# The expert outputs added in 128 partitions of 25 tokens, and an early K and V made among the first maxima

## The chip, the cores and the metric

The kernel runs on one core of a Trainium2 chip. The metric is the device time of one execution in microseconds (us). The engines are TensorE (PE, its weight loads PEld), VectorE (DVE), ScalarE (ACT), GpSimd (POOL) and SyncE (SP), which mostly issues DMAs; ACT and POOL issue some too.

## The reference, cut to what matters

```python
# x: (32, 100, 128), ctx: (32, 1444, 64); 16 heads of 8; 8 experts of width 352, 2 per token
def xattn(x, z, Wq, Wkv, Wo):                      # x after a layernorm
    Q = (x @ Wq.T).reshape(B, xN, 16, 8)
    K, V = split((z @ Wkv.T).reshape(B, zN, 2, 16, 8))
    attn = softmax(einsum('bqhd,bkhd->bhqk', Q, K) * SCALE)
    return einsum('bhqk,bkhd->bqhd', attn, V).reshape(B, xN, 128) @ Wo.T
def ffn(h, wqkv, w1, w2):                          # h after a layernorm
    logits = ...                                   # 8 per token, a small attention over the experts
    top2, idx = top_k(logits, 2); scores = softmax(top2)
    # for each token and each of its two experts: silu(a) * g @ w2[e].T, times its score, summed
x = x + tanh(g_xattn) * xattn(layernorm(x), ctx)
x = x + tanh(g_ffn) * ffn(layernorm(x))
```

## The kernel before, in words

There are 32 elements of 100 query tokens (`B`, `NQ`) with 1444 keys each. The kernel has three stages.

**Attention.** For each element the row maxima of the scores are found first: 39 matmuls (`make_scores`, L1342, 13 row tiles by 3 column chunks) into three PSUM banks used in turn (banks 4 to 6), each followed by a `TENSOR_REDUCE` on DVE (`take_max`, L981). `join_max` and `part_max` turn the maxima into two rows that SP puts into `q_stack` (`max_rows`, L520). Then the scores are made anew with the keys on the partitions (`scores`, L1441), exponentiated on ACT (`exps`, L795) and multiplied with V (`product`, L1455). K of an element is made in two halves (`make_k`, L1320; copied out by ACT in `take_k` L712 and `high_k` L721; split by POOL in `part_k`), V likewise (`make_v` L1331, `take_v` L734 and L737). The order of all this small work is written out by hand: `schedule()` puts each use ("k", "v", "s" for a maximum's matmul, "m", ...) into a place of the loop over elements `i` and key tiles `m`; `FIRST` is the list that is done before the loop. `lay_out()` walks that list and gives every use the next one of the three banks, or the next two for "k" and "v"; `BEFORE` holds whose banks a use must see freed. In `FIRST` all 39 maxima of element 0 come before `("k", 1, 0)`, `("k", 1, 1)`; after them four maxima of element 1, then `("v", 0, 0)`, `("v", 0, 1)`, then nine more maxima of element 1. The loop begins with `scores(0, 0)`, which waits for the stacked K and Q and for the maxima's rows of element 0.

The token rows lie in `xs`, 100 partitions (the tokens of an element) by 32 x 128 values. `add_y(b)` adds the attention's result into `xs` (L1022), and the second layernorm and the routing of groups of four elements read it.

**Experts.** Each token's normalized row is scattered to DRAM in the order of its experts (`put_rows`, POOL L602). SP loads w1 during the last element (L536) and w2 after it (L539), writes some zero rows (L542, L467), and then loads 57 tiles of 128 rows (`load_tile`, L557, four slots in turn). Each tile goes through `turn_x`, w1, silu, product, transpose and w2 on PE (L1493, L1507, L1527, L1518), ACT (L858, L871, L876, L878) and DVE (`take_dest` L1271 and L1272, L1281, L1286), and POOL scatters its result into `y_d` in DRAM (`put_tile`, L602): row `n * TOK + token` for a token's n-th expert. `take_dest(s)` waits for the scatter of tile s - 4.

**Last stage.** When all scatters have landed, SP issues 16 loads (L564) of `y_d` into `y_in`, eight chunks of four elements for each of the two experts; DVE adds each into `xs` (L1298, 16 additions of 100 x 512), and SP writes each chunk to `out` (L569, 8 DMAs):

```python
for c in range(NCH):
    for n in (0, 1):
        sp.dma_start(y_in[n][:, c * CB * D:(c + 1) * CB * D].rearrange("q (b d) -> q b d", b=CB),
                     y_d[n * TOK + c * CT:n * TOK + (c + 1) * CT].rearrange("(b q) d -> q b d", b=CB)) \
            .then_inc(y_back[c], DMA)
```

A partition holds one token of each element there, so a chunk is 100 x 4 pieces of 128 floats (512 bytes) in DRAM.

Of the kernel before, what the change touches and what calls it, by code (L numbers as in the profile page):

```python
# [64 lines left out]
CB = 4  # L65
CT = CB * NQ
NCH = B // CB
FT = [(0, 128), (128, 128), (256, 96)]
# [28 lines left out]
def schedule():  # L97
# [79 lines left out]
FIRST = [("k", 0, 0), ("k", 0, 1), ("x", 0, 0), ("q", 0, 0)] + [("s", 0, n) for n in range(SM)] + [("m", 0, 0)] \  # L177
    + [("k", 1, 0), ("k", 1, 1)] + [("s", 1, n) for n in range(4)] + [("v", 0, 0), ("v", 0, 1)] \
    + [("s", 1, n) for n in range(4, AHEAD)]
# [46 lines left out]
def build(nc, x, ctx_t, g_x, g_f, wq_t, wk_t, wv_t, wo_t, wr_t, w1_t, w2_t,  # L226
          ident, head_mask, pick_num, pick_den, rank, pack, out):
    with ExitStack() as stack:
# [7 lines left out]
        xs = sb("xs", [NQ, B * D])  # L236
# [72 lines left out]
        y_in = [k_flat[0:NQ, n * B * D:(n + 1) * B * D] for n in (0, 1)]  # L309
# [106 lines left out]
        y_back = [sem(f"y_back{n}") for n in range(NCH)]  # L416
# [59 lines left out]
        def _(sp):  # L476
# [5 lines left out]
            def load_x(first, last, done):  # L482
                sp.dma_start(xs[:, first * D:last * D].rearrange("q (b d) -> q b d", d=D),
                             x[first:last].rearrange("b q d -> q b d")).then_inc(done, DMA)
# [36 lines left out]

            sp.wait_ge(zeroed, 3)
# [5 lines left out]
            for i in range(B - 1):  # L528
                if i + 2 < B:
                    sp.wait_ge(v_made, (i + 1) * 2)  # L530
                    load_ctx(i + 2)
                stacks(i + 1)
                max_rows(i + 1)

# [5 lines left out]

            sp.wait_ge(zeros_ready, 2)
# [17 lines left out]
            tiles(load_tile)  # L559
            for slot in range(SLOTS):  # L560
                sp.wait_ge(t_y_out[slot], len(range(slot, TILES, SLOTS)) * DMA)
            for c in range(NCH):
                for n in (0, 1):
                    sp.dma_start(y_in[n][:, c * CB * D:(c + 1) * CB * D].rearrange("q (b d) -> q b d", b=CB),  # L564
                                 y_d[n * TOK + c * CT:n * TOK + (c + 1) * CT].rearrange("(b q) d -> q b d", b=CB)) \
                        .then_inc(y_back[c], DMA)
            for c in range(NCH):
                sp.wait_ge(added, 2 * c + 2)
                sp.dma_start(out[c * CB:(c + 1) * CB].rearrange("b q d -> q b d"),  # L569
                             xs[:, c * CB * D:(c + 1) * CB * D].rearrange("q (b d) -> q b d", b=CB)) \  # L570
                    .then_inc(out_done, DMA)
            sp.wait_ge(out_done, NCH * DMA)

# [99 lines left out]
        def _(act):  # L673
# [207 lines left out]
            tiles(act_tile, lag=1)  # L881


        @block.vector
        def _(dve):
# [56 lines left out]
            def norm_chunk(c):  # L942
                after()
                if c >= 2:
                    dve.wait_ge(xn_turned, c - 1)
                for t in range(CB):
                    b = c * CB + t
                    ins = dve.tensor_scalar(xn[:, c % 2, t * D:(t + 1) * D], xs[:, b * D:(b + 1) * D],
                                            mean[:, b:b + 1], rstd[:, b:b + 1], ALU.subtract, ALU.mult)
                ins.then_inc(xn_ready, 1)  # L950
# [14 lines left out]
            def statistics(b):  # L965
                dve.bn_stats(stats[:, bass.ds(b * 6, 6)], xs[:, bass.ds(b * D, D)]).then_inc(stats_ready, 1)  # L966
# [51 lines left out]
            def add_y(b):  # L1018

                dve.wait_ge(y_made, b + 1)  # L1020
                row = xs[:, b * D:(b + 1) * D]
# [6 lines left out]
            def second_norm(g, n):  # L1028
# [37 lines left out]
                elif n == 11:  # L1066
# [3 lines left out]
                    for j, b in enumerate(group):  # L1070
                        row = xs[:, b * D:(b + 1) * D].unsqueeze(1).to_broadcast([NQ, 2, D])
# [219 lines left out]

            for c in range(NCH):
                dve.wait_ge(y_back[c], 2 * DMA)
                for n in (0, 1):
                    at_ = slice(c * CB * D, (c + 1) * CB * D)
                    if n:
                        dve.wait_ge(added, 2 * c + 1)
                    dve.tensor_tensor(xs[:, at_], xs[:, at_], y_in[n][:, at_], ALU.add).then_inc(added, 1)  # L1298
# [299 lines left out]
```

## Time and profile before

| | |
|---|---|
| median of 3 runs | 1381.6 us (1378.6 to 1382.71) |
| the profiled execution | 1376.86 us |
| its span, first to last instruction | 1375.1 us |
| PE, DVE, ACT, POOL busy | 90%, 72%, 62%, 41% of the span |
| mean granted TensorE clock | 0.977 of full speed |
| bytes moved by DMA | 113.74 MB, mean 83 GB/s |

The span is the profiled execution's, so a sum of changes is made against 1376.86 us and then carried to the median. Busy shares are means over the three stages, which have different limits; the first 70 us and the last 30 us are best read by themselves.

### The profile page before, as it was taken

The numbers are of one execution on the slowest core, as the hardware profiler recorded it, in microseconds if no ns is written. First come the engines' busy times: TensorE is split into PE (matmuls) and PEld (weight loads), VectorE is DVE, ScalarE is ACT, GpSimd is POOL, SyncE is SP. The second block draws the span as 40 slices with busy tenths as digits, with TensorE's granted clock in tenths as the row PEclk, the third lists the DMA queues.
The fourth block names the chain that finished last, engine by engine and source line by source line (L and its number), as shares of the span: only waits on it lengthen the run. The fifth ranks groups of instructions, "written<-read, shape, count | busy, mean of one in ns | idle before, by whom it ended". The sixth has DMA issues, their size and how long they took to land.

```text
span 1375.1 us, 33660 instructions
## 1 busy us (share of the span) xinstructions
PE 1241.9 (90%) x12768; PEld 742.6 (54%) x12768; DVE 987.7 (72%) x2295; ACT 855.7 (62%) x1453; POOL 558.9 (41%) x560
## 2 busy tenths in 40 slices
PE   5899899999999999999999999999999999389990
PEld 1255555555555555555555555555555556267880
DVE  5687777777778777877787787878787875534443
ACT  1267666766766676767776676667677767245550
POOL 6325433432643354335433543364336420424440
PEclk9999999999999999999999999999999999789995
DMA  5766556666666666665666566656666755312215
GB/s 105 94 77 82 71 65 76 82 81 82 94 82 82 82 92 83 80 77 82 88 78 82 77 90 78 82 77 90 77 85 86 96 69 120 91 50 59 59 54 151
DMA packets 95149, 113.74 MB, mean 83 GB/s; under 512 B 38240, under 2 KB 64480, under 8 KB 94862
## 3 DMA queue, kind: packets, MB, share of 16 engines
q1 hardware_dynamic: 89070, 104.03, 54.7%
q0 software_dynamic: 4896, 7.09, 2.4%
q8 instruction: 104, 1.70, 0.6%
q14 instruction: 55, 0.45, 0.2%
q10 hardware_dynamic: 1024, 0.46, 0.1%
HBM read 25.57 MB, written 9.77 MB: 26 GB/s over the span
## 4 chain that ended last, share of the span: by engine, by line
PE 70%; DVE 17%; issue 5%; ACT 3%; DMA 2%; SPq 1%; POOL 1%; ACTq 0%; POOLq 0%; DVEq 0%
PE ps L1455 18%; PE ps L1342 16%; PE ps L1441 16%; DVE maxes L981 12%; PE ps L1507 5%; PE ps L1331 4%; PE ps L1320 4%; PE ps L1518 3%; PE ps L1527 1%; SPq L564 1%; ACT probs L795 1%; DVE stats L966 1%; DVE xs L1022 1%; PE ps L1363 1%; PE ps L1376 0%
## 5 line engine op out<-in xcount | busy, mean ns | idle before, releaser
L981 DVE TENSOR_REDUCE maxes<-ps 128x1 f32<-128x482 f32 (+3 forms) x1248 | 752.5, 649 | 204.9 <-PE ps L1342 199.2
L795 ACT ACTIVATE probs<-ps 128x800 f32<-128x800 f32 (+1 forms) x768 | 616.5, 839 | 211.0 <-PE ps L1441 206.7
L1342 PE MATMUL ps<-k_hi,q_block 128*128 128x482 bf16 (+3 forms) x1248 | 413.0, 381 | 38.3 <-DVE maxes L981 15.7
L1441 PE MATMUL ps<-q_stack,k_stack 98*128 98x200 bf16 (+1 forms) x3072 | 359.1, 250 | 4.5 <-issue 3.4
L1455 PE MATMUL ps<-probs,v_ones 128*32 128x200 f32 x6144 | 344.3, 340 | 4.0 <-issue 3.9
L1441 PEld LDWEIGHTS ps<-q_stack,k_stack 98*128 98x128 bf16 (+1 forms) x3072 | 269.1, 101 | 99.0 <-issue 47.0
L626 POOL TENSOR_TENSOR k_mid<-k_full,k_hi 128x361 bf16<-128x361 f32 x128 | 112.4, 878 | 421.8 <-ACT k_hi L721 421.8
L1455 PEld LDWEIGHTS ps<-probs,v_ones 128*32 128x32 f32 x6144 | 160.7, 109 | 149.9 <-issue 76.6
L1342 PEld LDWEIGHTS ps<-k_hi,q_block 128*128 128x128 bf16 (+1 forms) x1248 | 110.0, 98 | 203.7 <-DVE maxes L981 95.9
L631 POOL TENSOR_TENSOR k_lo<-k_rest,k_mid 128x361 bf16<-128x361 f32 x128 | 112.8, 881 | 10.0
L628 POOL TENSOR_TENSOR k_rest<-k_full,k_hi 128x361 f32<-128x361 f32 x128 | 112.7, 880 | 0.0
L615 POOL TENSOR_TENSOR q_block<-q_part,hmask 128x1600 bf16<-128x1600 bf16 x32 | 91.8, 2870 | 43.8 <-ACT q_full L701 22.4
L712 ACT ACTIVATE k_full<-ps 128x361 f32<-128x361 f32 (+1 forms) x86 | 50.9, 618 | 85.1 <-PE ps L1320 85.1
L602 POOL DMA_INDIRECT sorted_rows<-choice,place x64 | 64.0, 1001 | 90.0 <-DVE place L1183 73.1
L734 ACT ACTIVATE v_ones<-ps 128x256 f32<-128x256 f32 (+1 forms) x128 | 50.1, 434 | 72.4 <-PE ps L1331 72.4
L602 POOL DMA_INDIRECT expert_out<-v_ones,t_dest x57 | 54.7, 959 | 90.5 <-DVE v_ones L1286 87.3
L1507 PE MATMUL ps<-k_stack,v_ones 128*128 x228 | 78.8, 469 | 0.0
L1320 PE MATMUL ps<-ctx,wk 64*128 64x361 f32 x256 | 58.9, 535 | 14.0 <-DMA wq<-in_wq_t 7.6
L1331 PE MATMUL ps<-wv,ctx 64*128 64x128 f32 (+1 forms) x768 | 61.7, 292 | 7.8 <-DVE maxes L981 5.0
L1331 PEld LDWEIGHTS ps<-wv,ctx 64*128 64x128 f32 (+1 forms) x768 | 48.7, 184 | 29.5 <-DVE maxes L981 26.0
L1281 DVE TENSOR_TENSOR v_ones<-v_ones,ps 128x352 f32<-128x352 f32 x57 | 29.7, 521 | 38.4 <-ACT v_ones L871 38.4
L1518 PEld LDWEIGHTS ps<-k_stack,v_ones 128*128 128x128 f32 x342 | 46.6, 191 | 14.9 <-issue 4.1
(140 smaller groups left out, 796.4 us busy)
## 6 DMA issues: line engine op xcount, KB each, us to landing
k_stack<-k_hi SPq DMA_DIRECT2D x96, 361.0 KB, 8.7
k_stack<-k_mid SPq DMA_DIRECT2D x64, 361.0 KB, 14.8
ctx<-in_ctx_t SPq DMA_DIRECT2D x64, 180.5 KB, 3.5
k_stack<-k_lo SPq DMA_DIRECT2D x32, 361.0 KB, 17.7
q_stack<-q_part SPq DMA_DIRECT2D x384, 12.5 KB
v_ones<-sorted_rows SPq DMA_DIRECT2D x57, 65.0 KB
k_stack<-expert_out SPq DMA_DIRECT2D x16, 200.0 KB
k_stack<-in_w_t SPq DMA_DIRECT2D x1, 2816.0 KB, 9.3
```

The lines of the kernel that those rows point to most:

```text
L602: pool.indirect_dma_start(dst, bass.IndirectOffsetOnAxis(ap=where, axis=0), src, None) \
L626: pool.tensor_tensor(k_mid[:, par, of], k_full[:, of], k_hi[:, par, of], ALU.subtract) \
L628: pool.tensor_tensor(k_rest[:, of], k_full[:, of], k_hi[:, par, of], ALU.subtract) \
L631: pool.tensor_tensor(k_lo[:, par, of], k_rest[:, of], k_mid[:, par, of], ALU.subtract) \
L795: act.activation(probs[0:r, u % 4, :].rearrange("p (a n) -> p a n", a=2), ps[0:r, 2 * (u % 2):2 * (u % 2) + 2, 0:CT], ACT.Exp).then_inc(ex ...
L981: dve.tensor_reduce(maxes[0:r, b % 2, t, c:c + 1], ps[0:r, BANKS["s", b, n][0], 0:CH[c]], AX.X, ALU.max).then_inc(sm_taken, 1)
L1320: mm = pe.matmul(ps[:, banks[h], 0:QUARTER], wk[half, :], ctx[half, b % 2, c * QUARTER:(c + 1) * QUARTER], start=True, stop=True)
L1331: mm = pe.matmul(ps[0:r, banks[h], at_:at_ + D], ctx[rows, b % 2, t * 128:t * 128 + r], wv[rows, :], start=True, stop=True)
L1342: pe.matmul(ps[0:r, BANKS["s", b, n][0], 0:CH[c]], rows, k_hi[:, b % 2, CO[c]:CO[c] + CH[c]], start=True, stop=True).then_inc(sm_made, 1)
L1441: mm = pe.matmul(ps[0:r, 2 * (u % 2) + n // 2, (n % 2) * PW:(n % 2 + 1) * PW], k_stack[0:KROWS, i % 2, hp, at_:at_ + r], q_stack[0:KROWS, ...
L1455: mm = pe.matmul(ps[32 * n:32 * n + 32, OB, half * PW:(half + 1) * PW], v_ones[:, i % 2, t, 4 * half + n, :], probs[:, u % 4, n * PW:(n + ...
L1507: mm = pe.matmul(ps[:, 2 * par + n, 0:F], t_x[:, par, :], w1[:, bass.ds(e * (2 * F) + n * F, F)], start=True, stop=True)
```

## The change

Two things. First, K of element 1 and V of element 0 are made earlier in `FIRST`: after the maxima 20, 24, 28 and 32 of element 0 instead of behind all of them. Second, the last stage has another layout: partition q holds the 25 successive tokens 25q to 25q + 24 of the 3200 (`TP` = 25). For that, x after attention is written to DRAM (`x_d`) in chunks of four elements during the attention loop (`keep_x`, 8 DMAs on SP), read back into `xs` in the new layout during the expert tiles (behind the tile loads 8, 20, 32 and 44), and the expert outputs are loaded in four parts of 8, 7, 6 and 4 tokens (`PARTS`), those of the first expert on SP's queue and those of the second on ACT's. DVE makes 8 additions instead of 16, and 4 DMAs write the output. `xs` has 128 partitions now, of which the attention uses `xs[0:NQ]`, as before.

```diff
+TP = B * NQ // 128
+PARTS = [(0, 8), (8, 15), (15, 21), (21, 25)]
...
-FIRST = [("k", 0, 0), ("k", 0, 1), ("x", 0, 0), ("q", 0, 0)] + [("s", 0, n) for n in range(SM)] + [("m", 0, 0)] \
-    + [("k", 1, 0), ("k", 1, 1)] + [("s", 1, n) for n in range(4)] + [("v", 0, 0), ("v", 0, 1)] \
-    + [("s", 1, n) for n in range(4, AHEAD)]
+ASIDE = {20: ("k", 1, 0), 24: ("k", 1, 1), 28: ("v", 0, 0), 32: ("v", 0, 1)}
+FIRST = [("k", 0, 0), ("k", 0, 1), ("x", 0, 0), ("q", 0, 0)] \
+    + [use for n in range(SM) for use in [("s", 0, n)] + ([ASIDE[n]] if n in ASIDE else [])] \
+    + [("m", 0, 0)] + [("s", 1, n) for n in range(AHEAD)]
...
-        xs = sb("xs", [NQ, B * D])
+        xs = sb("xs", [128, B * D])
...
-        y_in = [k_flat[0:NQ, n * B * D:(n + 1) * B * D] for n in (0, 1)]
+        x_d = nc.dram_tensor("after_attention", [TOK, D], F32).ap()
+        y_in = [k_flat[:, n * TP * D:(n + 1) * TP * D] for n in (0, 1)]
+
+        def by_part(rows, p):
+
+            a, z = PARTS[p]
+            return rows.rearrange("(q t) d -> q t d", q=128)[:, a:z, :]
+
+        def part_of(tile, p):
+            a, z = PARTS[p]
+            return tile[:, a * D:z * D]
+
+        def in_rows(tile, p):
+            return part_of(tile, p).rearrange("q (t d) -> q t d", d=D)
...
+            def keep_x(c):
+                sp.wait_ge(y_added, (c + 1) * CB)
+                sp.dma_start(x_d[c * CT:(c + 1) * CT].rearrange("(b q) d -> q b d", b=CB),
+                             xs[0:NQ, c * CB * D:(c + 1) * CB * D].rearrange("q (b d) -> q b d", b=CB)) \
+                    .then_inc(x_out, DMA)
...
                 stacks(i + 1)
                 max_rows(i + 1)
+                if i % CB == 0 and i >= CB:
+                    keep_x(i // CB - 1)
...
+            keep_x(NCH - 1)
             sp.wait_ge(zeros_ready, 2)
...
-            tiles(load_tile)
+            def load_part(s, turn, slot):
+                load_tile(s, turn, slot)
+                if s % 12 == 8 and s < 12 * len(PARTS):
+                    sp.wait_ge(x_out, NCH * DMA)
+                    sp.dma_start(in_rows(xs, s // 12), by_part(x_d, s // 12)).then_inc(x_back, DMA)
+
+            tiles(load_part)
             for slot in range(SLOTS):
                 sp.wait_ge(t_y_out[slot], len(range(slot, TILES, SLOTS)) * DMA)
-            for c in range(NCH):
-                for n in (0, 1):
-                    sp.dma_start(y_in[n][:, c * CB * D:(c + 1) * CB * D].rearrange("q (b d) -> q b d", b=CB),
-                                 y_d[n * TOK + c * CT:n * TOK + (c + 1) * CT].rearrange("(b q) d -> q b d", b=CB)) \
-                        .then_inc(y_back[c], DMA)
-            for c in range(NCH):
-                sp.wait_ge(added, 2 * c + 2)
-                sp.dma_start(out[c * CB:(c + 1) * CB].rearrange("b q d -> q b d"),
-                             xs[:, c * CB * D:(c + 1) * CB * D].rearrange("q (b d) -> q b d", b=CB)) \
-                    .then_inc(out_done, DMA)
-            sp.wait_ge(out_done, NCH * DMA)
+            for p in range(len(PARTS)):
+                sp.dma_start(in_rows(y_in[0], p), by_part(y_d[0:TOK], p)).then_inc(y_back[p], DMA)
+            sp.wait_ge(x_back, len(PARTS) * DMA)
+            for p in range(len(PARTS)):
+                sp.wait_ge(added, 2 * p + 2)
+                sp.dma_start(by_part(out.rearrange("b q d -> (b q) d"), p), in_rows(xs, p)).then_inc(out_done, DMA)
+            sp.wait_ge(out_done, len(PARTS) * DMA)
...
             tiles(act_tile, lag=1)
+            for slot in range(SLOTS):
+                act.wait_ge(t_y_out[slot], len(range(slot, TILES, SLOTS)) * DMA)
+            for p in range(len(PARTS)):
+                act.dma_start(in_rows(y_in[1], p), by_part(y_d[TOK:2 * TOK], p)).then_inc(y_back[p], DMA)
...
-            for c in range(NCH):
-                dve.wait_ge(y_back[c], 2 * DMA)
+            dve.wait_ge(x_back, len(PARTS) * DMA)
+            for p in range(len(PARTS)):
+                dve.wait_ge(y_back[p], 2 * DMA)
+                x_part = part_of(xs, p)
                 for n in (0, 1):
-                    at_ = slice(c * CB * D, (c + 1) * CB * D)
                     if n:
-                        dve.wait_ge(added, 2 * c + 1)
-                    dve.tensor_tensor(xs[:, at_], xs[:, at_], y_in[n][:, at_], ALU.add).then_inc(added, 1)
+                        dve.wait_ge(added, 2 * p + 1)
+                    dve.tensor_tensor(x_part, x_part, part_of(y_in[n], p), ALU.add).then_inc(added, 1)
```

## Rows read from the trace of the kernel before

**Rows 1.** The page: the span in 40 equal slices.

```profile
PE   5899899999999999999999999999999999389990
GB/s 105 94 77 82 71 65 76 82 81 82 94 82 82 82 92 83 80 77 82 88 78 82 77 90 78 82 77 90 77 85 86 96 69 120 91 50 59 59 54 151
```

**Rows 2.** The last stage in order of time: start us, us, engine, what.

```profile
1348.32 14.47 SPq L564 DMA_DIRECT2D k_stack<-expert_out  x16
1352.54 1.42 DVE L1298 TENSOR_TENSOR xs<-xs,k_stack 100x512 f32<-100x512 f32 x2 [6.74 <-DMA k_stack<-expert_out]
...
1362.84 7.89 SPq L569 DMA_DIRECT2D out<-xs  x8
...
1367.26 1.42 DVE L1298 TENSOR_TENSOR xs<-xs,k_stack 100x512 f32<-100x512 f32 x2 [0.55 <-DMA k_stack<-expert_out]
```

**Rows 3.** Windows: w1's load, w2's load, the last stage; DMA share and GB/s last.

```profile
1156.00:1160.00 4.00, 4.00 (x58) 2.70 (x62) 1.28 (x7) 2.53 (x6) 0.00 (x0) 1.00 1.03 445
...
1178.00:1180.00 2.00, 1.74 (x35) 1.08 (x34) 1.14 (x8) 1.10 (x4) 0.00 (x0) 1.00 0.95 274
...
1356.00:1360.00 4.00, 0.00 (x0) 0.00 (x0) 2.53 (x5) 0.00 (x0) 0.00 (x0) 0.50 0.73 193
```

**Rows 4.** DMA issues: what, count, KB each, median us from issue to landing.

```profile
k_stack<-in_w_t SPq DMA_DIRECT2D x1, 2816.0 KB, 9.3
...
sorted_rows<-k_stack SPq DMA_DIRECT2D x1, 520.0 KB, 4.1
...
sorted_rows<-k_stack SPq DMA_DIRECT2D x4, 65.0 KB, 2.2
```

**Rows 5.** Groups of DVE by form: the additions, and the tiles' products.

```profile
L1298 DVE TENSOR_TENSOR xs<-xs,k_stack 100x512 f32<-100x512 f32 x16 | 11.1, 691 | 11.8 <-DMA k_stack<-expert_out 11.5
...
L1281 DVE TENSOR_TENSOR v_ones<-v_ones,ps 128x352 f32<-128x352 f32 x57 | 29.7, 521 | 38.4 <-ACT v_ones L871 38.4
```

**Rows 6.** SP's waits: line, waited for: us in total, times, longest.

```profile
SPq L479 <- PE ps L1331: 95.9, 30, 10.4
...
SPq L542 <- POOL k_stack L662: 11.5, 1, 11.5
...
SPq L228 <- DMA out<-xs: 3.9, 1, 3.9
```

**Rows 7.** The start in order of time, maxima of element 0 to the loop.

```profile
30.56 14.79 DVE L981 TENSOR_REDUCE maxes<-ps 128x1 f32<-128x482 f32 x26
...
46.45 0.28 DVE L1000 TENSOR_TENSOR max_row<-ps,max_row 13x128 bf16<-13x128 f32 x1
...
47.71 0.78 ACT L712 ACTIVATE k_full<-ps 128x722 f32<-128x722 f32 x1 [26.76 <-PE ps L1320]
...
48.62 1.57 PE L1320 MATMUL ps<-ctx,wk 64*128 64x361 f32 x4 [1.02 <-ACT k_full L712]
...
52.55 2.35 DVE L981 TENSOR_REDUCE maxes<-ps 128x1 f32<-128x482 f32 x4 [5.82 <-PE ps L1342]
...
57.19 1.65 PE L1331 MATMUL ps<-wv,ctx 64*128 64x128 f32 x12 [1.05 <-ACT v_ones L734]
...
59.39 0.66 DVE L981 TENSOR_REDUCE maxes<-ps 128x1 f32<-128x482 f32 x1 [4.49 <-PE ps L1342]
...
59.92 3.97 PE L1342 MATMUL ps<-k_hi,q_block 128*128 128x480 bf16 x8 [0.56 <-ACT v_ones L737]
...
60.53 4.62 DVE L981 TENSOR_REDUCE maxes<-ps 128x1 f32<-128x480 f32 x8 [0.48 <-PE ps L1342]
...
63.73 0.51 PE L1441 MATMUL ps<-q_stack,k_stack 98*128 98x200 bf16 x4
```

**Rows 8.** The expert tiles: DVE's waits, then one late scatter in time order.

```profile
DVE t_gate L1271 <- DMA expert_out<-v_ones,t_dest: 32.2, 47, 2.3
...
1267.99 0.15 DVE L1271 COPY t_gate<-v_ones 128x1 f32<-128x1 f32 x1 [2.33 <-DMA expert_out<-v_ones,t_dest]
...
1269.30 0.93 PE L1518 MATMUL ps<-k_stack,v_ones 128*128 x6 [0.38 <-DVE v_ones L1286]
```

More of the change, by code:

```diff
@@ L415, in build @@
         t_y_out = [sem(f"t_y_out{n}") for n in range(SLOTS)]
-        y_back = [sem(f"y_back{n}") for n in range(NCH)]
+        x_out = sem("x_out")
+        x_back = sem("x_back")
+        y_back = [sem(f"y_back{n}") for n in range(len(PARTS))]
         added = sem("added")
@@ L482, in load_x @@
             def load_x(first, last, done):
-                sp.dma_start(xs[:, first * D:last * D].rearrange("q (b d) -> q b d", d=D),
+                sp.dma_start(xs[0:NQ, first * D:last * D].rearrange("q (b d) -> q b d", d=D),
                              x[first:last].rearrange("b q d -> q b d")).then_inc(done, DMA)
@@ L947, in norm_chunk @@
                     b = c * CB + t
-                    ins = dve.tensor_scalar(xn[:, c % 2, t * D:(t + 1) * D], xs[:, b * D:(b + 1) * D],
+                    ins = dve.tensor_scalar(xn[:, c % 2, t * D:(t + 1) * D], xs[0:NQ, b * D:(b + 1) * D],
                                             mean[:, b:b + 1], rstd[:, b:b + 1], ALU.subtract, ALU.mult)
@@ L965, in statistics @@
             def statistics(b):
-                dve.bn_stats(stats[:, bass.ds(b * 6, 6)], xs[:, bass.ds(b * D, D)]).then_inc(stats_ready, 1)
+                dve.bn_stats(stats[:, bass.ds(b * 6, 6)], xs[0:NQ, bass.ds(b * D, D)]).then_inc(stats_ready, 1)
             dve.wait_ge(x_in[0], DMA)
@@ L1020, in add_y @@
                 dve.wait_ge(y_made, b + 1)
-                row = xs[:, b * D:(b + 1) * D]
+                row = xs[0:NQ, b * D:(b + 1) * D]
                 dve.scalar_tensor_tensor(row, ps[0:NQ, BANKS["y", b, 0][0], 0:D], g_tanh[:, 0:1], row, ALU.mult,
@@ L1070, in second_norm @@
                     for j, b in enumerate(group):
-                        row = xs[:, b * D:(b + 1) * D].unsqueeze(1).to_broadcast([NQ, 2, D])
+                        row = xs[0:NQ, b * D:(b + 1) * D].unsqueeze(1).to_broadcast([NQ, 2, D])
                         dve.tensor_scalar(choice[:, par, j, :, 0:D], row, ln[:, 1, j:j + 1], ln[:, 7, j:j + 1],
```

## The prediction

> **What bounds the kernel now.** I began with the page's 40 slices [rows 1]: PE is busy nine tenths or more in nearly all of them, but not in the first two (0 to 69 us) and not in the last, where the DMA moves most per second. The change touches just these two places, and work on the attention's own loop or on the tiles would be hidden or paid by PE. So I read the two ends in order of time.
>
> The end [rows 2]: when the last scatter has landed, SP issues 16 loads without a pause, 14.47 us; DVE's additions come in pairs of 1.42 us, each waiting for its loads; the 8 output DMAs are issued only behind all loads, and the last pair of additions starts at 1367.26. From the first load's issue to the span's end it is 1375.1 - 1348.32 = 26.8 us, and the additions are only 16 x 0.691 = 11.1 us of it [rows 3]. What sets the stage is the stream of loads: 193 GB/s with the DMA engines 0.73 busy in the window shown, against 445 GB/s for w1 and 274 for w2 [rows 4].
>
> The start [rows 5]: 26 maxima of element 0 run on DVE without a gap, 14.79 us or 0.57 each; then DVE is idle for 5.82 us (K of element 1), 4.49 and 0.48 us (V of element 0). PE makes K in 1.57 us and V in 1.65 and then waits for ACT's copies. These gaps are on the path, because the loop's first scores follow the last of these maxima.
>
> **The last stage, step by step.** A partition now reads 8, 7, 6 or 4 tokens that lie together in DRAM, up to 4096 bytes, where a piece was 512 bytes. No row has pieces of 4 KB, so I bound the rate: w2 in pieces of 512 bytes ran at 274 GB/s, w1 in rows of 22.5 KB at 445 [rows 4]. Over 16 engines that is 29.9 and 18.4 ns per 512 bytes, so a piece costs about 11.5 ns beside its bytes; 4 KB then take 8 x 18.4 + 11.5 = 159 ns, an estimate of 413 GB/s, and 2 KB one of 385. I take these, nearer to w1, since a piece's own cost is paid once in eight.
> The Trainium skill (DMA: Bandwidth & Descriptors, Specifications) sets a limit of some 358 GB/s per core on the DRAM side; w1's window at 445 [rows 4] goes against it, and by it the stage would be about 1 us longer.
>
> - First part: 8 x 512 bytes x 128 x 2 = 1.05 MB at 413 is 2.54 us. What a load takes beside its bytes: w1 landed in 9.3 us [rows 6], of which 2.88 MB / 445 is 6.5, leaving 2.8; before, the first pair (0.41 MB at 193, 2.1 us) let DVE start 4.2 us after the first issue, leaving 2.1. I take 2.5: DVE starts 5.0 us after the first issue.
> - Additions: 352 elements took 521 ns and 512 took 691 [rows 3], so 1.06 ns an element and 0.147 us each. 1024, 896, 768 and 512 elements are 1.23, 1.10, 0.96 and 0.69 us; twice each, with 0.02 between, 8.1 us (8.6 by 691 ns per 512). The later parts arrive 2.2, 1.9 and 1.3 us apart, sooner than the additions take (2.5, 2.2, 2.0), and the first part's output (0.52 MB, 1.3 us) uses up what is left over. So additions, not loads, set this stretch.
> - Last output: 0.26 MB at 385 is 0.7 us; a 65 KB write landed in 2.2 us [rows 6], 2.0 beside its bytes. With 0.2 for the output ahead of it and 0.1 for the issue: 3.0. SP ended its issues at 1370.73, waited 3.9 us [rows 7] and left 0.5 to the span's end; that 0.5 stays.
> - Sum: 5.0 + 8.1 + 3.0 + 0.5 = 16.6 us instead of 26.8: **10.2 us less**. With 445 GB/s and 2.1 it would be about 11 less. Half the loads are issued by ACT, which has nothing left to do then; eight issues in two queues are not the limit.
>
> **x through DRAM.** Eight writes of 200 KB on SP, one about 1 us to issue (7.89 for eight [rows 2]). Seven stand behind an element's maxima rows and ahead of the next context load; the value they wait for was added some five key tiles earlier, so they don't wait, and SP waits there for V anyway, 3.2 us a time (95.9 over 30 [rows 7]). Without that cover each costs the next context load 1 us, still ahead of its K. The eighth waits for the last `add_y`, ahead of the zero rows, for which SP waits 11.5 us [rows 7]. Cost 0. The four reads (0.52 MB and less, 1.3 us of the engines) stand behind tile loads, which run three tiles ahead. What they can make late is a scatter: DVE waits for one in most tiles, 32.2 us over 47 [rows 8], and behind it for silu, 38.4 over 57 [rows 3], so about 0.7 us more of lateness is free. One scatter that kept DVE 2.33 us cost PE 0.38 [rows 8]. Four such would be 1.5 us, none 0; I take **+0.3**, nearer to none, since a read holds the engines for only 1.3 us.
>
> **The early K and V.** Gone: 5.82 + 4.49 + 0.48 = 10.8 us of idle DVE [rows 5]. What comes instead: a K or V takes two of the three banks, so while it is made only one maximum can be reduced. PE begins it some 0.15 us after the second of the two maxima ahead is reduced (ACT's copy ended at 48.49, K began at 48.62 [rows 5]); DVE has one maximum left, 0.57. Then PE needs 1.57 for K, and 0.61 pass from a maximum's matmul to its reduction (59.92 to 60.53): idle 0.15 + 1.57 + 0.61 - 0.57 = 1.76. One maximum on, the next one's bank is held until ACT has copied: 0.05 + 0.78 + 0.13 = 0.96 behind K, less 0.57: 0.39. For V 1.84, and PE waited 1.08 (58.84 to 59.92), less 0.57: 0.51. Two of 2.15 and two of 2.35 make 9.0. **1.8 us less.** The bounds: if only PE's time counts beyond the overlapped maximum, about 1.05 each, 6.6 us less; if nothing overlaps (K's 1.57, 0.96, 0.61), 3.1 each, 1.7 more.
> Late next would be the maxima's rows of element 0, 9 us later: row at 46.73 + 9.0 = 55.7, issued by 57.3, landed by 59.5 at 2.2 us [rows 6], while the loop's first scores, at 63.73 now, come at 61.9. There are 2.4 us left. POOL's and ACT's part of K comes sooner than before. `xs[0:NQ]` costs nothing: the same shapes.
>
> **Sum.** -10.2 - 1.8 + 0.3 = -11.7: the profiled execution's 1376.86 us becomes 1365.2. The median shown, 1381.6, is 4.7 above that execution; carried to it the forecast is **1370 us**. A difference under 0.3% (4 us) is about what a measurement of this kernel can't tell from no change.
>
> **Rivals.**
> - The pieces stay at 512 bytes, eight to a partition. Then all 4.92 MB go at 274: 18 us from about 1349.6, with the last output behind the last additions near 1371: 4.2 less at the end, -5.7 in all, 1376. For it: no row shows a two-dimensional piece taken as one. Against: both sides lie together byte for byte.
> The Trainium skill (DMA: Bandwidth & Descriptors, Why a DMA increments its semaphore by 16 and not by 1) says that a descriptor moves one contiguous run of the last dimension, and that is 512 bytes as the views are written.
> - The rate stays near 193, because something in DRAM sets it: no gain at the end, -1.5, 1380. Against: the steady 0.73 of the engines in this stage, and 0.95 for w2's pieces of the same size [rows 4], point to engines unused rather than to DRAM.
> The same section says that a DMA runs on the largest number of engines up to 16 that divides its outer dimension, 10 for 100 partitions and 16 for 128; a busy share well under 1 agrees with it.
> - The start loses: nothing overlaps, +1.7 instead of -1.8: 1373.5.
> - The other side, slower: a read of x holds up scatters and tile loads, so that PE stops. It decides from (11.7 + 4) / 4 = 4 us for each read; then 1386. For it: DVE waits for scatters already. Against: 2.33 us of lateness cost 0.38.
>
> **How the numbers follow.** Forecast 0.62, with its own range of 1367 to 1373; 512-byte pieces 0.12; unchanged rate 0.09; start loses 0.13; slower 0.04. The range 1365 to 1377 holds the forecast with the start's better bound, the lost start and the small pieces, 0.87, some of it lost at the edges. Faster by over 0.3%: 0.62 + 0.13 and three quarters of 0.12, 0.84; within: the rest of that and 0.09, 0.12; slower 0.04.
>
> **What the profile after would show.** Right: four pairs of additions of 1024 to 512 elements without waits between them, 8 us, the first some 5 us behind the first issue; over 350 GB/s there; 16 to 17 us from the first load to the end; a gap of DVE of about 2 us at each K or V, four in all, and the loop's first scores near 62 us; tiles at their old pace. Wrong: DVE waiting for each part; a rate under 300; the first scores later than 63.7; PE idle behind scatters near tiles 8, 20, 32 and 44. The forecast falls if the loads don't become faster or if the tiles lose more than 4 us.

## The result, and the profile after

For reading the prediction: five of its group numbers don't agree with the printed ones. Where it says rows 3, 4, 5, 6 and 7, the numbers are in the printed groups 5, 3, 7, 4 and 6; its rows 1, 2 and 8 are as printed. From here on a group is named by its printed number.

The changed kernel takes 1369.73 us in the median of 4 runs (1366.94 to 1371.39), the kernel before 1382.15 (1378.6 to 1385.01): a ratio of 0.9909, 95% interval 0.988 to 0.9939, so 12 us less. The profiled execution took 1368.62 us with a span of 1366.8, 8.3 us less than the span before. A second set on another occasion gave 0.9905 (0.9875 to 0.9935).

The whole span of the changed kernel in 40 slices, as in [rows 1]:

```profile
PE   5799999999999999999999999999999999569994
...
GB/s 105 100 80 82 70 55 82 87 82 82 93 90 82 81 82 97 74 73 72 98 80 81 74 99 81 80 73 103 74 85 85 102 70 142 90 64 73 67 68 166
```

The last slice still belongs to the DMA, but it is shared with PE now: the tiles reach into it, and the stage behind them is shorter. That stage in order of time (start us, us, engine, what), against [rows 2]:

```profile
1351.45 2.03 SPq L596 DMA_DIRECT2D k_stack<-expert_out  x4
1351.46 2.28 ACTq L914 DMA_DIRECT2D k_stack<-expert_out  x4
1356.56 7.81 DVE L1332 TENSOR_TENSOR xs<-xs,k_stack 128x1024 f32<-128x1024 f32 x8 [7.62 <-DMA k_stack<-expert_out]
1359.12 5.61 SPq L600 DMA_DIRECT2D out<-xs  x4
```

From the first load to the end it is 1366.8 - 1351.45 = 15.35 us instead of 26.8. DVE waits once, 5.1 us behind the first issue, and then adds for 7.81 us without a gap. Three windows of this stage; the last columns are the granted clock, the DMA engines' share and GB/s:

```profile
1355.00:1357.00 2.00, 0.00 (x0) 0.00 (x0) 0.45 (x1) 0.00 (x0) 0.00 (x0) 0.50 1.02 414
1357.00:1359.00 2.00, 0.00 (x0) 0.00 (x0) 1.97 (x3) 0.00 (x0) 0.00 (x0) 0.50 1.03 415
...
1361.00:1363.00 2.00, 0.00 (x0) 0.00 (x0) 1.97 (x4) 0.00 (x0) 0.00 (x0) 0.50 1.03 416
```

Here 415 GB/s stand where [rows 3] had 193, and the engines' share is full, not 0.73. The two columns belong together: DVE is busy all the time, and so are the DMA engines.

The start in order of time, against [rows 7]; in brackets the idle time ahead of an instruction and who ended it:

```profile
34.70 1.57 PE L1354 MATMUL ps<-ctx,wk 64*128 64x361 f32 x4 [0.59 <-DVE maxes L1014]
...
36.82 0.66 DVE L1014 TENSOR_REDUCE maxes<-ps 128x1 f32<-128x482 f32 x1 [1.66 <-PE ps L1376]
...
37.81 1.79 DVE L1014 TENSOR_REDUCE maxes<-ps 128x1 f32<-128x482 f32 x3 [0.33 <-PE ps L1376]
...
50.42 0.66 DVE L1014 TENSOR_REDUCE maxes<-ps 128x1 f32<-128x482 f32 x1 [1.79 <-PE ps L1376]
...
51.50 2.91 DVE L1014 TENSOR_REDUCE maxes<-ps 128x1 f32<-128x482 f32 x5 [0.42 <-PE ps L1376]
...
54.45 0.20 DVE L1022 TENSOR_REDUCE neg_max<-maxes 128x13 f32<-128x39 f32 x1
...
61.72 0.51 PE L1475 MATMUL ps<-q_stack,k_stack 98*128 98x200 bf16 x4
```

Each K or V leaves DVE two gaps, a long one (1.66 to 1.79) and a short one (0.27 to 0.42), together 8.34 us. The loop's first scores begin at 61.72 instead of 63.73.

SP's waits, as in [rows 6]:

```profile
SPq L497 <- PE ps L1365: 80.8, 29, 3.5
...
SPq L569 <- POOL k_stack L691: 6.8, 1, 6.8
...
SPq L542 <- DVE xs L1055: 4.3, 1, 4.3
```

The wait for V has become shorter by about what the writes of x take (80.8 instead of 95.9), and the last write waits 4.3 us for `add_y`, out of the 11.5 that SP waited for the zero rows: both are hidden.

From these traces the pair of profiled executions comes out so, each number a difference of two starts:

| stretch | before | after | difference |
|---|---|---|---|
| start to the maxima's rows of element 1 | 89.11 | 86.81 | -2.3 |
| from there to the rows of element 31 (the loop) | 1058.5 | 1062.1 | +3.6 |
| from there to the last stage's first load | 200.7 | 202.6 | +1.9 |
| last stage | 26.8 | 15.35 | -11.4 |

The two ends gave 13.7 us, and 5.4 were lost between them in this pair. The question for the experiments is what the last stage owes to which part of its new layout, and whether the middle's loss belongs to the change.

### The profile page after: what moved, and what is told of

Same layout as the page of the kernel before. It is cut to its first block, busy times and chain, and to the rows that moved or that the text cites. A ratio compares the mean times of both kernels' runs of the same rounds, so it can differ in the third digit from the quotient of the medians.

```text
span 1366.8 us, 33655 instructions
## 1 busy us (share of the span) xinstructions
PE 1244.3 (91%) x12768; PEld 744.7 (54%) x12768; DVE 984.7 (72%) x2287; ACT 855.7 (63%) x1452; POOL 558.3 (41%) x560
## 4 chain that ended last, share of the span: by engine, by line
PE 70%; DVE 18%; issue 5%; ACT 3%; DMA 2%; POOL 1%; ACTq 0%; SPq 0%; POOLq 0%; DVEq 0%
PE ps L1489 18%; PE ps L1376 17%; PE ps L1475 16%; DVE maxes L1014 12%; PE ps L1365 4%; PE ps L1541 4%; PE ps L1354 4%; PE ps L1552 2%; PE ps L1561 1%; DMA expert_out<-v_ones,t_dest 1%; ACT probs L824 1%; DVE stats L999 1%; DVE xs L1332 1%; DVE xs L1055 1%; PE ps L1397 1%
## 5 line engine op out<-in xcount | busy, mean ns | idle before, releaser
L1376 PE MATMUL ps<-k_hi,q_block 128*128 128x482 bf16 (+3 forms) x1248 | 413.7, 382 | 38.8 <-DVE maxes L1014 15.5
```

The lines of the kernel that those rows point to most:

```text
L1376: pe.matmul(ps[0:r, BANKS["s", b, n][0], 0:CH[c]], rows, k_hi[:, b % 2, CO[c]:CO[c] + CH[c]], start=True, stop=True).then_inc(sm_made, 1)
```

## The experiments

Four stretches were read from each trace: when the loop's first scores begin, the loop from the rows of element 1 to those of element 31, the 57 tiles (first to last transpose of a product), and the last stage. All of them at once, in us; the ratio is to the kernel before where there were several runs:

| kernel | first scores | loop | tiles | last stage | time |
|---|---|---|---|---|---|
| before | 63.7 | 1058.5 | 129.0 | 26.8 | |
| changed | 61.7 | 1062.1 | 130.8 | 15.4 | 0.9909 |
| early K and V alone | 62.1 | 1061.6 | 129.5 | 26.5 | 0.9978 (0.996 to 0.9995) |
| last stage alone | 64.2 | 1063.9 | 131.1 | 15.3 | 0.9923 (0.9903 to 0.9943) |
| pieces of 512 bytes | 61.3 | 1061.3 | 130.9 | 18.6 | 0.993 (0.9905 to 0.9956) |
| x read early | 61.6 | 1059.1 | 130.2 | 15.4 | 0.9891 (0.9869 to 0.9913) |
| loads on SP alone | 62.4 | 1055.9 | 131.6 | 15.4 | 1364.41 us, one run |
| K beside Q's splitting | 60.2 | 1060.6 | 130.9 | 15.4 | 1366.21 us, one run |
| 100 partitions of 32 tokens | 62.0 | 1062.9 | 130.8 | 26.4 | 1381.97 us, one run |
| everything early | 57.7 | 1066.6 | 129.0 | 15.5 | 0.989 (0.9867 to 0.9914) |
| one addition | 60.1 | 1062.6 | 130.9 | 15.0 | 1368.07 us, one run |
| six parts | 62.3 | 1068.3 | 130.8 | 15.4 | 1376.31 us, one run |
| changed, again | 59.2 | 1062.2 | 131.3 | 15.3 | 0.9905 (0.9875 to 0.9935) |
| everything early, again | 57.3 | 1063.9 | 131.1 | 15.2 | 0.9872 (0.9843 to 0.9901) |

**The early K and V alone.** The kernel before with the new `FIRST`.

```diff
-FIRST = [...] + [("s", 0, n) for n in range(SM)] + [("m", 0, 0)] + [("k", 1, 0), ("k", 1, 1)] + ...
+ASIDE = {20: ("k", 1, 0), 24: ("k", 1, 1), 28: ("v", 0, 0), 32: ("v", 0, 1)}
+FIRST = [...] + [use for n in range(SM) for use in [("s", 0, n)] + ([ASIDE[n]] if n in ASIDE else [])] + ...
```

> The kernel before with the early K and V alone. Theory (the start's gain is the idle time of VectorE that goes, less the banks' stalls that come): the loop's first scores begin near 61.7 us instead of 63.7, the time is about 2 us less (ratio 0.9985). Rival (the loop takes the gain back, since it isn't bound by its start): the first scores come as early, but the last element's maxima rows come when they did before, and the time is the same within 0.5 us. A further question is the attention loop, which was 3.6 us longer in the changed kernel's trace from element 1's maxima rows to element 31's: if the writes of x cause it, it is about 1058.5 us here as in the kernel before; if it comes from stretches of lower granted clock, it may be longer here too, by about 2 us for each such stretch.

The first scores came at 62.09, 1.6 us sooner, and the ratio is 0.9978, 3 us less. The start's gain stands by itself, over 12 runs against 21. This one trace can't tell it from the rival: the rows of element 31 came at 1149.1 us against 1147.6 before. The loop was 1061.6 us here, without any write of x in it: 3.1 longer than in the trace of before, nearly as long as in the changed kernel's.

**The last stage alone.** The changed kernel with the old `FIRST`.

```diff
-ASIDE = {...}
-FIRST = (with ASIDE)
+FIRST = (as before)
```

> The changed kernel with the old order at the start, so x through DRAM and the new last stage alone. Theory: 15.4 us from the first load of the expert outputs to the end instead of 26.8, less some 2 us that the expert tiles lose to the reads of x: about 9.5 us less than before (ratio 0.993). Rival (the writes of x cost the attention loop 3.5 us as well): about 6 us less.

The last stage took 15.34 us, and the ratio 0.9923 is 10.6 us less. The rival, 3.5 us lost to the writes of x, isn't needed.

**Pieces of 512 bytes.** The same partitions, parts and queues; each DMA of the last stage is cut into pieces of one token.

```diff
-sp.dma_start(in_rows(y_in[0], p), by_part(y_d[0:TOK], p)).then_inc(y_back[p], DMA)
+sp.dma_start(in_rows(y_in[0], p), by_part(y_d[0:TOK], p), max_dma_last_dim=512).then_inc(y_back[p], DMA)
...
(the same for ACT's loads and for the output)
```

> The changed kernel with the last stage's loads and output cut into pieces of 512 bytes as they were, still from and to 128 partitions. Theory (the size of the pieces sets the rate): about 274 GB/s in the stage, as w2's load had, some 20 to 22 us from the first load to the end instead of 15.4, so 5 to 6 us slower than the changed kernel. Rival (the number of partitions set it, 100 against 128): over 380 GB/s and within 1 us of the changed kernel.

A window of its last stage:

```profile
1358.50:1360.50 2.00, 0.00 (x0) 0.00 (x0) 1.72 (x2) 0.00 (x0) 0.00 (x0) 0.50 1.17 291
```

And DVE at its second part, in order of time, where it waits 1.05 us for the load:

```profile
1361.31 2.22 DVE L1332 TENSOR_TENSOR xs<-xs,k_stack 128x896 f32<-128x896 f32 x2 [1.05 <-DMA k_stack<-expert_out]
```

291 GB/s and 18.6 us: between the two expectations. The trace counts 9808 packets for the stage, about as many as before (9840), and 1736 in the changed kernel. So the size of the pieces is worth 3.2 us of the stage's 11.4, and 8.2 came with pieces as small as before.

**100 partitions of 32 tokens.** The other half of the question: pieces of up to 5 KB, but 100 partitions.

```diff
-TP = B * NQ // 128
-PARTS = [(0, 8), (8, 15), (15, 21), (21, 25)]
+TP = B
+PARTS = [(0, 10), (10, 19), (19, 27), (27, 32)]
...
(the views with 100 rows instead of 128)
```

> The changed kernel with the last stage in 100 partitions of 32 successive tokens (parts of 10, 9, 8 and 5), so pieces of up to 5 KB but 100 partitions. Theory (pieces and partitions both count: 193 GB/s with 100 and 291 with 128 partitions at 512 bytes): about two thirds of 415, 260 to 280 GB/s, a stage of 20 to 22 us. Rival (with large pieces the number of partitions doesn't matter): over 380 GB/s and, with 10 us of additions, a stage of 17 us.

Two windows of its loads:

```profile
1359.00:1361.00 2.00, 0.00 (x0) 0.00 (x0) 0.00 (x0) 0.00 (x0) 0.00 (x0) 0.50 0.61 168
1361.00:1363.00 2.00, 0.00 (x0) 0.00 (x0) 0.20 (x1) 0.00 (x0) 0.00 (x0) 0.50 0.64 177
```

Its first additions, in order of time, 11.51 us of idle DVE ahead of them:

```profile
1362.80 3.02 DVE L1332 TENSOR_TENSOR xs<-xs,k_stack 100x1280 f32<-100x1280 f32 x2 [11.51 <-DMA k_stack<-expert_out]
```

Both expectations were too good: 26.4 us, no better than before, though there are 12 issues instead of 24. The DMA engines' share stood at 0.61 to 0.64 while loads were queued behind one another. The Trainium skill (DMA: Bandwidth & Descriptors, Why a DMA increments its semaphore by 16 and not by 1) has a DMA run on the largest number of engines up to 16 that divides its outer dimension, 10 for 100 partitions; 10 of 16 is 0.625, and this run agrees with it. The two kernels with pieces of 512 bytes agree as well: the 0.73 of the kernel before is ten sixteenths of the 1.17 over 128 partitions, and 193 GB/s over ten engines and 291 over sixteen are 19.3 and 18.2 an engine.

The share stays where it is, but the rate does not. Until 1365 us it is 168 to 196 GB/s, and later it rises:

```profile
1371.00:1373.00 2.00, 0.00 (x0) 0.00 (x0) 1.59 (x2) 0.00 (x0) 0.00 (x0) 0.50 0.65 256
```

Ten sixteenths of 415 are 259, so 256 is about what ten engines can be expected to move, and the slow beginning made the stage as long as the old one. Why the first large loads were slow is open. A partition's rows begin 16,384 bytes apart in DRAM here and 12,800 in the changed kernel, and no run separates that from the number of partitions. So 128 partitions are worth 8.2 us with small pieces, and pieces of 4 KB 3.2 more over 128 partitions; what large pieces alone are worth over 100 this layout doesn't settle.

**Loads on SP alone.** All eight on one queue, in the order of the parts.

```diff
+for n in (0, 1):
+    sp.dma_start(in_rows(y_in[n], p), by_part(y_d[n * TOK:(n + 1) * TOK], p)).then_inc(y_back[p], DMA)
...
-act.dma_start(in_rows(y_in[1], p), by_part(y_d[TOK:2 * TOK], p)).then_inc(y_back[p], DMA)
```

> The changed kernel with all eight loads of the last stage issued by SP, none by ACT. Theory (the stage runs at the rate of the DMA engines, 415 GB/s, and an issue takes 0.43 us): the loads are queued in 3.5 us, faster than they land, so the stage from its first load to the end stays at 15.3 us, 0.5 us more at the most, and VectorE starts within 0.5 us of 5.1 us behind the first load. Rival (the split over two queues gave part of the gain): over 1 us longer.

15.37 us, and DVE started 5.1 us behind the first load: the second queue is worth nothing here.

**One addition.** DVE adds only the first expert's outputs; the second's are loaded and waited for, and the output lacks them.

```diff
-sp.wait_ge(added, 2 * p + 2)
+sp.wait_ge(added, p + 1)
...
-for n in (0, 1):
-    if n:
-        dve.wait_ge(added, 2 * p + 1)
-    dve.tensor_tensor(x_part, x_part, part_of(y_in[n], p), ALU.add).then_inc(added, 1)
+dve.tensor_tensor(x_part, x_part, part_of(y_in[0], p), ALU.add).then_inc(added, 1)
```

> The changed kernel with only the first expert's outputs added in the last stage; the second's are loaded and waited for, but not added, so the output lacks them. VectorE has 3.9 us instead of 7.8 there. Theory (additions set the stretch from the first landing to the last output, as the prediction put it): the stage becomes 3.5 us or more shorter than 15.4 us. Rival (the DMA engines, which are full from 1353 to 1363 us, set it as much): VectorE waits for each part, and the stage is 14 to 15 us.

DVE in order of time in its last stage:

```profile
1356.39 1.23 DVE L1329 TENSOR_TENSOR xs<-xs,k_stack 128x1024 f32<-128x1024 f32 x1 [7.67 <-DMA k_stack<-expert_out]
...
1358.77 1.09 DVE L1329 TENSOR_TENSOR xs<-xs,k_stack 128x896 f32<-128x896 f32 x1 [1.16 <-DMA k_stack<-expert_out]
1360.66 0.96 DVE L1329 TENSOR_TENSOR xs<-xs,k_stack 128x768 f32<-128x768 f32 x1 [0.80 <-DMA k_stack<-expert_out]
1361.95 0.69 DVE L1329 TENSOR_TENSOR xs<-xs,k_stack 128x512 f32<-128x512 f32 x1 [0.33 <-DMA k_stack<-expert_out]
```

With half the additions DVE waits for each part, and the stage is 14.96 us, only 0.4 shorter. The DMA engines set it.

**Six parts.** Smaller parts at both ends, with the early read of x described next.

```diff
-PARTS = [(0, 8), (8, 15), (15, 21), (21, 25)]
+PARTS = [(0, 3), (3, 8), (8, 14), (14, 20), (20, 23), (23, 25)]
```

> The early read of x, with the tokens of a partition in six parts of 3, 5, 6, 6, 3 and 2 instead of four of 8, 7, 6 and 4, so the first addition comes sooner and the last output is smaller. Theory (additions set the stage behind a first landing): VectorE starts 3.9 us behind the first load instead of 5.1, and the stage is 1.5 us shorter, 13.9 us. Rival (the DMA engines are full anyway, and 4.92 MB at 415 GB/s are 11.9 us): 15 us, 0.5 us less at the most.

DVE did start sooner, 3.3 us behind the first load, and the stage was still 15.39 us: 4.92 MB at 415 GB/s are 11.9 us, and what lies ahead of the first and behind the last byte fills the rest. The long time of this run, 1376.31 us, comes from its loop, 1068.3 us.

**x read early.** The four reads go ahead of the zero rows, behind the last layernorm.

```diff
 keep_x(NCH - 1)
+sp.wait_ge(norm_ready, len(GROUPS))
+sp.wait_ge(x_out, NCH * DMA)
+for p in range(len(PARTS)):
+    sp.dma_start(in_rows(xs, p), by_part(x_d, p)).then_inc(x_back, DMA)
 sp.wait_ge(zeros_ready, 2)
...
-            tiles(load_part)
+            tiles(load_tile)
```

> The changed kernel with x read back in one go ahead of the expert tiles, behind the last layernorm, when SP and the DMA engines have little to do, instead of beside the tiles. Theory (each read made a scatter late and cost PE 0.4 to 1.1 us): the tiles take 129 us as in the kernel before instead of 130.8, and the time is about 2 us less than the changed kernel's. Rival (such stalls come by themselves, as one does in the kernel before): the same time within 0.5 us, with late scatters at other tiles.

The tiles took 130.2 us, between the two expectations, and late scatters came without any read: tile to tile 0.52, 0.38 and 0.75 us over the usual 2.29 at the tiles 17, 23 and 29, the very places where the changed kernel lost 1.1, 0.55 and 0.74. So much of what I had put down to the reads comes by itself. One stall does go with a read: near tile 5, behind the first one, the changed kernel and the other seven traces with reads beside the tiles lost 0.3 to 0.9 us; of the six without only one lost anything there, 0.32. At tile 17, where the second read is issued, the eight lost 0.48 to 1.49 us and the six 0.62 or less, so part of that stall may be the read's too. Over all traces the tiles take 131.0 us with the reads (eight traces, 130.8 to 131.6) and 129.9 without (six, 129.0 to 131.1): 1.1 us between means, beside a spread of 2.1 without any read.

The recurring tiles have something in common. Each trace has 104 packets of 16,384 bytes in a queue that its page calls instruction:

```profile
q8 instruction: 104, 1.70, 0.6%
```

Among the tiles one of them lands every six tiles or so. In the fourteen traces 41 steps from tile to tile are late by over 0.25 us at the tiles 10, 17, 23, 29 or 30, 36, 42 and 49, and each of them ends 3.15 to 3.72 us behind the end of such a packet, which is so for one in ten of all steps. The stall near tile 5 has no such packet in six of the eight traces with reads. No run changed these packets, so that they make the scatters late is not shown.

The reads of the changed kernel on SP's queue, in order of time:

```profile
1222.50 1.40 SPq L590 DMA_DIRECT2D xs<-after_attention  x1
...
1250.24 0.44 SPq L590 DMA_DIRECT2D xs<-after_attention  x1
```

**K beside Q's splitting.** One number changes: element 1's first half of K behind maximum 12, where DVE is busy for 2.9 us with other work.

```diff
-ASIDE = {20: ("k", 1, 0), 24: ("k", 1, 1), 28: ("v", 0, 0), 32: ("v", 0, 1)}
+ASIDE = {12: ("k", 1, 0), 24: ("k", 1, 1), 28: ("v", 0, 0), 32: ("v", 0, 1)}
```

> The changed kernel with the first half of element 1's K made behind maximum 12 instead of 20, where VectorE splits Q for 2.9 us and TensorE has nothing to do. Theory (a K costs VectorE 2.1 us because only one maximum is left to reduce while it is made): this K costs nothing there, and the loop's first scores come 2.1 us earlier than in the changed kernel, near 59.6 us. Rival (the cost lies in TensorE's and ScalarE's extra work, wherever it is): they stay near 61.7 us.

```profile
27.72 1.58 PE L1354 MATMUL ps<-ctx,wk 64*128 64x361 f32 x4 [0.59 <-DVE maxes L1014]
...
31.03 6.87 DVE L1014 TENSOR_REDUCE maxes<-ps 128x1 f32<-128x482 f32 x12
```

DVE goes through 12 maxima behind this K without a gap. Its six remaining gaps add up to 6.33 us where the changed kernel's eight are 8.34, with every K at 1.57 to 1.58 us in both, so the K's place is worth 2.0 us, as the banks' account has it. The first scores came at 60.18, though the splitting ended 0.5 us later (31.03 instead of 30.55). By themselves they would not show it: the nine traces with the unchanged new start had them at 59.2 to 62.4.

**Everything early.** The early read, V's weights loaded sooner, element 0's V split around: first half ahead of all maxima, second behind maximum 12; only the two K's remain among the later maxima.

```diff
-ASIDE = {20: ("k", 1, 0), 24: ("k", 1, 1), 28: ("v", 0, 0), 32: ("v", 0, 1)}
-FIRST = [("k", 0, 0), ("k", 0, 1), ("x", 0, 0), ("q", 0, 0)] \
+ASIDE = {12: ("v", 0, 1), 24: ("k", 1, 0), 28: ("k", 1, 1)}
+FIRST = [("k", 0, 0), ("k", 0, 1), ("x", 0, 0), ("q", 0, 0), ("v", 0, 0)] \
...
+for dst in (wv[0:L, :], wv[L:2 * L, :]):
+    sp.dma_start(dst, wv_t).then_inc(wv_in, DMA)
```

> x read back ahead of the tiles, as tried by itself, and another start: the weights of V loaded sooner, the first half of element 0's V made ahead of all maxima while TensorE waits for GpSimd's block of Q, its second half behind maximum 12 beside the splitting of Q, and the two halves of element 1's K behind maxima 24 and 28. Theory: only the two K's still cost 2.1 us each, so the first scores come near 57.2 us instead of 61.7, and the time is 4 to 6 us less than the changed kernel's: ratio 0.987 to 0.988 to the kernel before. Rival (V ahead of the maxima delays the first of them, since it holds two of three banks until ScalarE has copied): the first scores come no earlier than 60 us, and the time is that of the early read alone.

The first scores came at 57.70, 4 us sooner than in the changed kernel's first trace, but the loop took 1066.6 us, and the ratio was 0.989. So both it and the changed kernel were run once more, side by side on one chip.

> The changed kernel again, beside the version with everything early on the same chip. Theory (the loop's lengths differ by chance, by the granted clock behind TensorE's pauses near 148, 187, 224, 298 and 586 us): a ratio of 0.990 to 0.992 to the kernel before; in the trace a start near 61.7 us, a last stage of 15.4 us, and a loop between 1055 and 1066 us. Rival (the first four runs were lucky): a ratio over 0.994.

> The version with the early read of x and the early V and K, again. Theory (4 us from the start and 1.3 us from the tiles are there in every run, beside the loop's chance): 4 to 6 us less than the changed kernel, a ratio of 0.986 to 0.988. Rival (an earlier start is lost again in the loop, whose pauses and clock then cost more, 1066.6 us in the one trace so far): the same as the changed kernel within 2 us, with a loop over 1064 us again.

The changed kernel gave 0.9905 (1368.91 us in the median of 8 runs), the early version 0.9872 (1365.31 us, 4 runs): 3.6 us less, somewhat less than expected, and the intervals overlap, so the difference isn't clear of the noise. The direction agrees with its start, which was earlier in both traces: its four gaps of DVE are 4.19 us in either. The rival's number came true as well, nearly: a loop of 1063.9 us; but the changed kernel's own loop was 1062.2 beside it, so nothing here shows that the loop is long because the start is early. The ratio of 0.9872 is the lowest of all kernels tried, but this version's first set gave 0.989, and x read early alone 0.9891.

**What makes the loop long.** The loop was 1055.9 to 1068.3 us long with no order among the edits. PE stops at the same places of its program for 1.2 to 4.3 us, with nothing that it waits for ("issue"): between 219 and 228 us and between 293 and 305 us in all fourteen traces, between 144 and 151 us in thirteen. Behind some of these stops the granted clock falls, behind others not. The stop in the changed kernel, in order of time:

```profile
225.25 0.67 PE L1489 MATMUL ps<-probs,v_ones 128*32 128x200 f32 x8 [2.97 <-issue]
```

The stretch around it in windows, with busy time of PE, PE's weight loads, DVE, ACT and POOL, then the granted clock, the DMA engines' share and GB/s:

```profile
220.00:240.00 20.00, 17.03 (x189) 9.42 (x177) 13.59 (x31) 10.88 (x16) 7.50 (x10) 0.91 0.35 38
```

The same window of the kernel with all loads on SP, which had the shortest loop:

```profile
220.00:240.00 20.00, 19.84 (x232) 11.92 (x233) 16.17 (x37) 14.67 (x22) 6.25 (x5) 1.00 0.39 65
```

And that of the six parts, which had the longest:

```profile
220.00:240.00 20.00, 16.50 (x159) 8.88 (x159) 11.42 (x22) 10.09 (x14) 9.27 (x11) 0.83 0.47 50
```

In the same 20 us PE ran 232, 189 and 159 matmuls, at a clock of 1.00, 0.91 and 0.83, though these three kernels have the same loop. (With the loads on SP the stop ended at 218.92 us, just ahead of this window, and was 1.64 us long; in the six parts it was 3.50.) Adding up what the clock lacks of 1 over the 108 stretches of 10 us between 70 and 1150 us gives 1.7 us for the kernel before and for the loads on SP, whose loops are the two shortest (1058.5 and 1055.9); 6.8 for the changed kernel (1062.1); 10.2 and 11.9 for everything early and the six parts, which have the two longest (1066.6 and 1068.3). Over all fourteen traces the loop's length goes with this sum (1.7 to 11.9 us, correlation 0.87) and with the sum of the stops over 1 us (9.4 to 13.6 us, 0.83). Nothing ties the 3.6 us that the loop lost in the first pair to the change: the early K and V alone lost 3.1 without any write of x, and the kernel with the loads on SP, which has all the writes, ran its loop faster than the kernel before; a cost of 2 us would be lost in this spread. What PE waits for at these places its waits don't name, but the traces point to the instruction queue: in the fourteen traces there are 73 such stops of over 1 us between 70 and 1150 us, and every one ends 1.24 to 2.04 us behind the end of a packet of 16,384 bytes there, which is so for some 7% of times taken at random. No run changed this loading, so the cause is argued and not shown, and why the stops differ in length from trace to trace stays open.

## Why the forecast came out, and which of its steps missed

**The size of the gain.** The forecast was 11.7 us less, at 1370; the medians differ by 12.4, at 1369.73. The two halves add up: 3.0 us for the start alone and 10.6 for the last stage alone, against 12.4 and 13.1 for both in the two sets. The profiled pair differs by only 8.3 us, 3.4 less than the sum forecast; the loop, 3.6 us longer in this pair, accounts for that. One profiled execution against another would have put this change a third too low.

**The last stage, its total.** Forecast 16.6 us, measured 15.35. The first addition came 5.1 us behind the first issue (5.0 forecast), the rate was 415 GB/s (estimate 413), the additions took 7.81 us (8.1), and from their end to the span's end it was 1366.8 - 1364.37 = 2.4 us (3.5 forecast; the 2.0 us that a write was given beside its bytes was too much here). The Trainium skill (DMA: Bandwidth & Descriptors, Specifications) has some 358 GB/s as the limit of a core on the DRAM side, half of what two cores share. This kernel, on one core, was not held to it: the three windows shown stood at 414 to 416.

**The step that failed: "additions, not loads, set this stretch".** The lack of gaps between the additions looked like proof of it, and was none. Half the additions saved 0.4 us (14.96), and a first addition 1.8 us sooner saved nothing (15.39), while the engines' share was 1.03. In the changed kernel the transfers, the writes of the output included, set the stage. The forecast had counted only the first part's output against the loads. The sum came out all the same because additions and transfers happen to take about as long here, which is luck, and the step would have misled whoever had gone on to speed up the additions.

**The rivals at the end.** The pieces land as up to 4 KB (1736 packets in the stage, where pieces of 512 bytes make 9808), so they were not cut at the last dimension of the views, and the first rival did not come about; but its price was wrong. With 512-byte pieces the stage would have been 18.6 us, 8.2 less than before and not 4.2, at 291 GB/s where 274 was assumed. The second rival, a rate that stays near 193, falls as argued, by the engines that were unused: a share of 0.73 and 193 GB/s with 100 partitions, 1.17 and 291 with 128 partitions and pieces just as small. What the forecast did not see is how much of the gain this is: 8.2 us with the partitions alone, 11.4 with the larger pieces as well, and 0.4 with larger pieces over 100 partitions, in a layout whose first loads were slow for a reason that isn't known. The forecast had put the gain down to the size of the pieces, and named the engines only among the rivals.

**The start.** Forecast 1.8 us less; the first scores came 2.0 sooner, in the kernel with this part alone 1.6. The gaps are the ones worked out: 1.66 to 1.79 where 1.76 and 1.84 stood, 0.27 to 0.42 where 0.39 and 0.51 stood, together 8.3 us instead of 9.0. The same account holds where DVE has other work at that time: behind maximum 12 a K leaves no gap, 2.0 us less. Element 0's rows were in time.

**x through DRAM.** No cost of the writes is seen, as forecast: SP's wait for V is shorter by about what they take, and PE waits for no context load in either trace; 2 us more in the loop could not be told from its spread. The four reads were put at 0.3 us and came out at about 1.1 (131.0 against 129.9 us for the tiles), inside the bound of 1.5 but nearer to it. The traces without reads differ by 2.1 us among themselves, so only the stall behind the first read can be put down to them. The rival on the slower side, 4 us a read, had nothing in its favour. Late scatters did appear, at other tiles than forecast, and without any read as well.

## What to carry to other kernels

Where a stream of DMAs sets the end of a kernel, look first at the DMA engines' share in that window: at 0.6 to 0.75 with loads queued there are engines unused, and here 128 partitions instead of 100 brought 8.2 us and larger pieces 3.2 more on top of them. When two resources come out full at once, the absence of gaps names neither: halve one of them and see. Work for PE that must be slipped in among reductions on another engine belongs where that engine is busy with something else, not evenly among them.

## What the runs showed of the hardware that I had not expected

Large pieces over 100 partitions ran at 168 and 177 GB/s among the first loads, less than the 193 of the kernel before with 512-byte pieces over the same 100 partitions, and reached 256 later at the same share of the engines. So a share of 0.61 to 0.65 went with rates that differ by half, and the share alone doesn't tell the rate.

The start can also come sooner by itself. In the second trace of the changed kernel the same K took 1.58 and then 0.88 us, where both took 1.57 in its first trace, with a granted clock of 1.00 in either window:

```profile
34.94 1.58 PE L1354 MATMUL ps<-ctx,wk 64*128 64x361 f32 x4 [0.60 <-DVE maxes L1014]
...
39.43 0.88 PE L1354 MATMUL ps<-ctx,wk 64*128 64x361 f32 x4 [0.61 <-DVE maxes L1014]
```

Its first scores came at 59.2 instead of 61.7, so 2.5 us of the start are open to this. The two durations differ by a factor of 1.8, near that of TensorE's two levels, but if PE was at the higher one here, what brought it there is not seen in the rows. For the same reason the first scores of a single trace can't price the start of the early version: its 57.7 and 57.3 stand against both 61.7 and 59.2. The gaps can, where every K takes the same 1.57 to 1.58 us: 4.19 us against the 8.34 of the changed kernel's first trace, 5.58 in its second.

And stops of PE recur at the same places of its program, each of them behind a packet of the instruction queue. Their lengths, and the lower clock behind some of them, go with loops that differ by 12 us between traces: as much as the whole change.
